# Two plain gathers per tile, a three-operation join, and three tiles joined by GpSimd

## What was changed

The gather that adds is replaced by a plain gather to a second place: `picked` gets a second half, and both gathers of a tile are issued one after the other. A join is now three operations: add the two rows, multiply by gb, add x. GpSimd does the joins of tiles 6, 7 and 11, tiles 6 and 7 after the last far gather and before the first near one, tile 11 after the last near gather. VectorE does the other nine; within the slot loop it does up to four operations in three slots instead of six in seven. The sync engine waits for the joins of either engine, and the store of tile 11 comes last.

```diff
@@ -63,8 +63,8 @@
 LATER_MIXES = EXPERTS - 2
 JOINS = NT + HALF
 GATHERS = 5
-GATHER_LEAD = 3
-JOIN_OPS = 2
+JOIN_OPS = 3
+POOL_JOINS = (6, 7, 11)
 DENSE_EARLY = 2
 NEAR_PIECES = [0, 2, 5, 8, 11]
 
@@ -129,7 +129,7 @@
 
 def joins_by(i):
 
-    return max(0, (i - 1) * 6 // 7)
+    return max(0, 4 * (i - 1) // 3)
 
 
 def cuts_before(q):
@@ -316,7 +316,7 @@
 
         we_raw = at("we_raw", [P, EXPERTS, KE, E], F32, h1_at)
         x_rows1 = at("x_rows1", [P, FREE, HALF, EW], F32, h1_at)
-        picked = at("picked", [P, JOINS, E], F32, v_at)
+        picked = at("picked", [P, FREE, JOINS, E], F32, v_at)
         we_hi = at("we_hi", [P, KE, EXPERTS, O], F32R, kv_at)
         we_lo = at("we_lo", [P, KE, EXPERTS, O], F32R, kv_at + 16384)
         slot_rows = at("slot_rows", [P, HELD_SLOTS, EW], F32, q_at)
@@ -472,6 +472,8 @@
         y_stored = [sem(f"y_stored{i}") for i in range(SLOT_OUT)]
         gathered = [sem(f"gathered{i}") for i in range(GATHERS)]
         join_step, joined_set, joined_done, row1_again = sem("join_step"), sem("joined_set"), sem("joined_done"), sem("row1_again")
+        pool_joined = sem("pool_joined")
+        vector_joins = [j for j in range(JOINS) if j not in POOL_JOINS]
         bias_in, bias_step, bias_set = sem("bias_in"), sem("bias_step"), sem("bias_set")
         wo_scaled, we_in = sem("wo_scaled"), sem("we_in")
         we_t, we_hi_set, we_lo_set = sem("we_t"), sem("we_hi_set"), sem("we_lo_set")
@@ -584,8 +586,11 @@
 
             def store_joined(j):
 
-                sp.wait_ge(joined_set, j + 1)
-                sp.dma_start(out_tiles[:, j, :], picked[:, j, :]).then_inc(joined_done, 16)
+                if j in POOL_JOINS:
+                    sp.wait_ge(pool_joined, POOL_JOINS.index(j) + 1)
+                else:
+                    sp.wait_ge(joined_set, vector_joins.index(j) + 1)
+                sp.dma_start(out_tiles[:, j, :], picked[:, 0, j, :]).then_inc(joined_done, 16)
 
             def store_mixed(d):
 
@@ -607,12 +612,13 @@
             for j in range(joins_by(SLOTS1 - 1) // JOIN_OPS, in_slots):
                 store_joined(j)
             store_mixed(1)
-            for j in range(in_slots, NT + 1):
+            for j in range(in_slots, NT):
                 store_joined(j)
             store_mixed(2)
-            for j in range(NT + 1, JOINS):
+            for j in range(NT, JOINS - 1):
                 store_joined(j)
             store_mixed(3)
+            store_joined(JOINS - 1)
             sp.wait_ge(joined_done, 16 * JOINS)
             sp.wait_ge(out_done, 16 * HALF)
 
@@ -899,7 +905,7 @@
                         slot_dram1, bass.IndirectOffsetOnAxis(ap=n_place_u[:, f, m:m + 1], axis=0),
                         x_rows1[:, f, m, :], None).then_inc(scattered1, 16)
 
-            def gather_first(j):
+            def gather(j):
 
                 if j == 0:
                     for i in range(SLOT_OUT):
@@ -911,17 +917,21 @@
                     pool.wait_ge(gathered[j % GATHERS], 32 * (j // GATHERS))
                 i = j % NT
                 rows, place = (y_dram, r_place_u) if j < NT else (y_dram1, n_place_u)
-                pool.indirect_dma_start(picked[:, j, :], None, rows,
-                                        bass.IndirectOffsetOnAxis(ap=place[:, 0, i:i + 1], axis=0)).then_inc(gathered[j % GATHERS], 16)
-
-            def gather_second(j):
-
-                pool.wait_ge(gathered[j % GATHERS], 32 * (j // GATHERS) + 16)
-                i = j % NT
-                rows, place = (y_dram, r_place_u) if j < NT else (y_dram1, n_place_u)
-                pool.indirect_dma_start(picked[:, j, :], None, rows,
-                                        bass.IndirectOffsetOnAxis(ap=place[:, 1, i:i + 1], axis=0),
-                                        compute_op=ALU.add).then_inc(gathered[j % GATHERS], 16)
+                for f in range(FREE):
+                    pool.indirect_dma_start(
+                        picked[:, f, j, :], None, rows,
+                        bass.IndirectOffsetOnAxis(ap=place[:, f, i:i + 1], axis=0)).then_inc(gathered[j % GATHERS], 16)
+
+            def pool_join(j):
+
+                done = 3 * NT + FREE + 2 * POOL_JOINS.index(j)
+                pool.wait_ge(gathered[j % GATHERS], 32 * (j // GATHERS + 1))
+                pool.tensor_tensor(picked[:, 0, j, :], picked[:, 0, j, :], picked[:, 1, j, :], ALU.add).then_inc(rows_step, 1)
+                pool.wait_ge(rows_step, done + 1)
+                pool.tensor_tensor(picked[:, 0, j, :], picked[:, 0, j, :], mod_rows0[:, 1, :] if j < NT else mod_rows1[:, 0, :],
+                                   ALU.mult).then_inc(rows_step, 1)
+                pool.wait_ge(rows_step, done + 2)
+                pool.tensor_tensor(picked[:, 0, j, :], picked[:, 0, j, :], acc[:, j, :], ALU.add).then_inc(pool_joined, 1)
 
             inverse_deviation2(0)
             inverse_deviation2(1)
@@ -939,11 +949,11 @@
             for m in range(HALF):
                 scatter_again(m)
             for lo, hi in ((0, NT), (NT, JOINS)):
-                for j in range(lo, hi + GATHER_LEAD - 1):
-                    if j < hi:
-                        gather_first(j)
-                    if j >= lo + GATHER_LEAD - 1:
-                        gather_second(j - GATHER_LEAD + 1)
+                for j in range(lo, hi):
+                    gather(j)
+                for j in POOL_JOINS:
+                    if lo <= j < hi:
+                        pool_join(j)
 
 
         @block.tensor
@@ -2331,13 +2341,16 @@
 
             def join_part(j, k):
 
+                first, second, o = picked[:, 0, j, :], picked[:, 1, j, :], 2 * vector_joins.index(j)
                 if k == 0:
                     dve.wait_ge(gathered[j % GATHERS], 32 * (j // GATHERS + 1))
-                    nc.vector.tensor_tensor(picked[:, j, :], picked[:, j, :], row_of["gb0" if j < NT else "gb1"],
-                                            ALU.mult).then_inc(join_step, 1)
+                    nc.vector.tensor_tensor(first, first, second, ALU.add).then_inc(join_step, 1)
+                elif k == 1:
+                    dve.wait_ge(join_step, o + 1)
+                    nc.vector.tensor_tensor(first, first, row_of["gb0" if j < NT else "gb1"], ALU.mult).then_inc(join_step, 1)
                 else:
-                    dve.wait_ge(join_step, j + 1)
-                    nc.vector.tensor_tensor(picked[:, j, :], picked[:, j, :], acc[:, j, :], ALU.add).then_inc(joined_set, 1)
+                    dve.wait_ge(join_step, o + 2)
+                    nc.vector.tensor_tensor(first, first, acc[:, j, :], ALU.add).then_inc(joined_set, 1)
 
             def join(j):
 
@@ -2401,12 +2414,13 @@
             mix(1, {}, range(2 * DENSE_EARLY, EXPERTS))
             finish(1)
             hidden2_lo(3)
-            for j in range(joins_by(SLOTS1) // JOIN_OPS, NT):
-                join(j)
-            mix(2, {3: (NT,)})
+            mix(2, {})
             finish(2)
-            mix(3, {3: (NT + 1, NT + 2), 5: (NT + 3,)})
+            join(NT)
+            mix(3, {3: (NT + 1,), 5: (NT + 2,)})
             finish(3)
+            if JOINS - 1 not in POOL_JOINS:
+                join(JOINS - 1)
 
 
 # ---- launch: one core; inputs and outputs as the reference has them ----
```

## The program it belongs to

```python
x = x + ga * attention(layernorm(x) * (1 + ca) + sa)
h = layernorm(x) * (1 + cb) + sb
top_vals, top_idx = top_k(h @ gate_w.T, 2)
w = softmax(top_vals)
y_all = einsum('td,eod->teo', h, expert_w) + expert_b
y_sel = take_along_axis(y_all, top_idx[:, :, None], axis=1)
out = x + gb * sum(y_sel * w[:, :, None], axis=1)
```

## Baseline

| what | us |
|---|---|
| median of 3 runs (lowest, highest) | 895.49 (895.3, 895.76) |
| the profiled execution's own time | 897.63 |
| its span in the profile | 895.8 |
| PE / DVE / ACT / POOL busy | 867.2 / 738.1 / 541.0 / 331.2 |
| first far gather starts on POOL | 845.39 |
| last far gather starts, busy 1.54 | 869.93 |
| first near gather starts | 875.50 |
| last store issued | 893.38 |

### Profiler output for the unedited kernel

How to read it: one execution, slowest core, us unless ns; L and a number is a source line. 1 busy time by engine, 2 the same in 40 slices (tenths; PEclk the granted TensorE clock), 3 DMA queues, 4 the chain that set the end, 5 groups by cost and what they waited for, 6 DMA issues and landing times.

```text
span 895.8 us, 16944 instructions
## 1 busy us (share of the span) xinstructions
PE 867.2 (97%) x5399; PEld 769.9 (86%) x5399; DVE 738.1 (82%) x1680; ACT 541.0 (60%) x1239; POOL 331.2 (37%) x397
## 2 busy tenths in 40 slices
PE   5999999999999999999999999999999999999995
PEld 5778888888888888888888988999898888889884
DVE  6687888888888888878878888888888989888656
ACT  4477666666666666664566666666666666666450
POOL 4454222222222222231434444444422223576574
PEclk9999999999999999999999999999999999999999
DMA  7000620000000000210000000000000000452594
GB/s 247 7 12 12 225 74 14 12 12 12 12 12 12 12 12 12 78 35 7 1 25 13 14 12 13 13 12 13 13 13 13 13 12 19 131 186 72 176 241 110
DMA packets 37833, 43.29 MB, mean 48 GB/s; under 512 B 3092, under 2 KB 35382, under 8 KB 37686
## 3 DMA queue, kind: packets, MB, share of 16 engines
q1 hardware_dynamic: 34248, 36.10, 12.7%
q0 software_dynamic: 3456, 6.34, 2.9%
q10 hardware_dynamic: 64, 0.02, 0.0%
HBM read 32.18 MB, written 15.33 MB: 53 GB/s over the span
## 4 chain that ended last, share of the span: by engine, by line
PE 87%; DVE 4%; DMA 3%; POOL 2%; ACT 2%; issue 1%; SPq 0%; POOLq 0%; DVEq 0%; ACTq 0%
PE ps_t L1080 13%; PE ps_s L969 8%; PE ps_s L973 8%; PE ps_s L970 8%; PE ps_o L961 7%; PE ps_o L965 7%; PE ps_o L962 7%; PE ps_m L969 3%; PE ps_m L973 3%; PE ps_m L970 3%; PE ps_m L961 3%; PE ps_m L965 3%; PE ps_m L962 3%; PE ps_o L1090 1%; DMA picked<-slot_out_dram,r_place_u 1%
## 5 line engine op out<-in xcount | busy, mean ns | idle before, releaser
L1437 ACT ACTIVATE pt_hi<-ps_t 128x512 fp32r<-128x512 f32 (+2 forms) x320 | 171.0, 534 | 124.3 <-PE ps_t L1080 123.9
L1487 ACT ACTIVATE probs<-ps_s,neg_max 128x128 f32<-128x128 f32 (+7 forms) x256 | 190.1, 743 | 79.6 <-DVE neg_max L1860 77.2
L1869 DVE TENSOR_TENSOR pt_lo<-ps_t,pt_hi 128x512 fp32r<-128x512 f32 (+2 forms) x320 | 192.5, 602 | 12.9 <-ACT pt_hi L1437 9.0
L1860 DVE TENSOR_REDUCE neg_max<-ps_s 128x1 f32<-128x128 f32 (+7 forms) x256 | 192.5, 752 | 3.7
L719 POOL TENSOR_TENSOR q_lo<-raw,q_hi 128x512 fp32r<-128x512 f32 x60 | 77.4, 1290 | 310.9 <-ACT q_hi L1437 310.8
L1080 PE MATMUL ps_t<-ident,probs 128*128 128x128 f32 x1152 | 188.6, 272 | 0.9 <-DVE pt_lo L1869 0.9
L1080 PEld LDWEIGHTS ps_t<-ident,probs 128*128 128x128 f32 x1152 | 141.8, 141 | 20.6 <-DVE pt_lo L1869 4.9
L969 PE MATMUL ps_s<-k_hi,q_hi 128*128 128x512 f32 (+2 forms) x354 | 148.5, 420 | 2.4 <-ACT probs L1487 2.4
L1907 DVE SCALAR_TENSOR_TENSOR acc<-ps_m,rsum,acc 128x256 f32<-128x256 f32 x256 | 111.4, 477 | 16.2 <-PE ps_m L973 15.6
L973 PE MATMUL ps_s<-k_hi,q_lo 128*128 128x512 f32 (+2 forms) x354 | 123.4, 349 | 0.0
L1854 DVE TENSOR_TENSOR ps_s<-ps_s,mask 128x128 f32<-128x128 f32 x256 | 75.7, 296 | 57.1 <-PE ps_s L973 49.6
(11 more groups left out here) (331 smaller groups left out, 1715.3 us busy)
## 6 DMA issues: line engine op xcount, KB each, us to landing
slot_out_dram<-y_slot SPq DMA_DIRECT2D x38, 128.0 KB, 2.4
wq_raw<-in_L_attn_wq_dram SPq DMA_DIRECT2D x32, 128.0 KB, 2.4
wo_raw<-in_L_attn_wo_dram SPq DMA_DIRECT2D x32, 128.0 KB, 2.0
wkv_raw<-in_L_attn_wkv_dram SPq DMA_DIRECT2D x2, 1024.0 KB, 6.5
acc<-in_L_attn_x_dram SPq DMA_DIRECT2D x2, 1024.0 KB, 16.0
we_raw<-in_L_ffn_expert_w_dram SPq DMA_DIRECT2D x1, 2048.0 KB, 8.8
slot_rows_dram<-in_L_attn_x_dram SPq DMA_DIRECT2D x1, 1950.0 KB, 16.7
out_dram<-picked SPq DMA_DIRECT2D x12, 128.0 KB, 3.0
```

What stands on the lines that cost most here:

```text
L1437: return nc.scalar.activation(dst, src, ACT.Copy, scale=scale)
L1487: nc.scalar.activation(probs[par][:, prob_offset(i):prob_offset(i) + w], ps_s[:, i % 2, col:col + w], ACT.Exp, bias=neg_max[:, par, i:i + ...
L1860: nc.vector.tensor_reduce(neg_max[:, par, i:i + 1], ps_s[:, i % 2, col:col + w], AXIS_X, ALU.max, negate=True).then_inc(max_set, 1)
L1869: nc.vector.tensor_tensor(pt_lo[:, q % PT, lo:CH], ps_t[:, q % 2, lo:CH], pt_hi[:, q % PT, lo:CH].bitcast(F32), ALU.subtract).then_inc(pt_ ...
```

## On the chip

The edit hardly moved the run time (-0.43%).

The kernel after takes 892.98 us (median of 13 runs, 891.24 to 895.16); the kernel before took 897.27 us on the same chips (13 runs). The ratio is 0.9957, with an interval of 0.9945 to 0.9969 (the two medians alone divide to 0.9952): faster by 0.43%, which is 3.9 us of 895.49 (2.8 to 4.9). The two profiled spans, 895.8 and 891.4 us, differ by 4.4 us.

What follows compares the result with a forecast made beforehand. The end was taken to hang on last slot store, near gathers, joins and last store: store issued near 888.6 plus 2.4 us gives near 891 against 895.8, a 4.8 us gain. Predicted 890.7 us, range 888.3 to 893.2.

Steps and rivals of the forecast that it cites:

- The premise that TensorE was no longer the limit in the last 50 us: Last 50 us: the end hangs on last slot store, near gathers, VectorE's joins and mixes, and last store, not on TensorE.
- Far gathers over at about 866: Far gathers on GpSimd: eight pairs shrink from 26 us (845.4 to 871.5) to about 21 us, ending about 866.
- VectorE's waits for them mostly gone: Slot loop: rows landing sooner take most of VectorE's 7.5 us of waits, of which only 1.6 us reached TensorE.
- The slot loop was to end perhaps 1.5 us sooner: End of the slot loop: perhaps 1.5 us sooner, with its last store landing near 872.5.
- GpSimd's joins of tiles 6 and 7 done near 871: Between far and near gathers: six GpSimd operations of 736 ns, about 5 us with issue, done near 871 to 872, just hidden.
- Last slot stored near 872.5: End of the slot loop: its last store lands near 872.5, against 874.5 before.
- near gathers from 873, last issue 882, landing 885.8: Near gathers start 2.5 us sooner; eight plain issues of 1.28 us; last lands near 885.8 against 890.3 before.
- GpSimd's join of tile 11 behind it (2.5 us): After the last near landing: three GpSimd operations of 736 ns with waits, 2.5 us; store issued near 888.6.
- VectorE was forecast to end near 888: End of the kernel: VectorE's extra operation for three near tiles and its mix end near 888.
- The slower outcome that was feared: Slot loop: quicker gathers crowd slot stores, near gathers start 2 us later, end about 897.5; chance of slower 0.04.

## Afterwards

### Why the prediction was right in direction and wrong in what sets the end

The main cause of the gain is the plain gather. Before, each second row was added by the gather itself, which held GpSimd for 1.58 us; a plain gather holds it for 0.95 us and waits for no partner. With plain gathers and every join back on VectorE the kernel took 0.9968 times the time before (0.9955 to 0.998); with the adding gathers put back and GpSimd's joins kept it took 1.0018 (1.0008 to 1.0027). In the profiles the stretch from VectorE's first mix operation to the end is 51.95 us with adding gathers and GpSimd's joins, 46.91 us in the kernel after and 46.80 us with plain gathers and no join on GpSimd. Of the first step, 3.1 us lie ahead of the last store. The other 1.9 us come behind it: with adding gathers GpSimd ends its join of tile 11 so late that its own end, 4.25 us after that join, becomes the end of the program. With plain gathers and every join on VectorE GpSimd's end plays no part.

One part is not shown. The order in which VectorE takes the near joins changed too and was never tried alone. With this order, adding gathers and GpSimd's joins the last store came 1.45 us sooner than before in the profiles, while the time was 1.0018 of before.

- Forecast: 4.8 us gained (890.7 from 895.49, range 888.3 to 893.2). Measured: 0.43%, 3.9 us of 895.49 (2.8 to 4.9), so the direction was right and the size about 0.9 us too large. The kernel before itself ran at 897.27 us beside the kernel after; on that level 0.9957 is 893.4 us, just above the range, while the median 892.98 lies just inside it. The profiled spans differ by 4.4 us. The sum came this close because two of its terms were off in opposite directions, as told below: that part is luck.
- The premise that TensorE was no longer the limit in the last 50 us: wrong for both kernels. TensorE stood in the chain that ended last until 868.9 before and until 877.6 after.
- Far gathers over at about 866, VectorE's waits for them mostly gone: right. They end at 865.21, and the 7.5 us of waits are zero. The slot loop was to end perhaps 1.5 us sooner: it was 1.8 us in the profiles (ScalarE's last slot output starts at 868.10 instead of 869.87).
- GpSimd's joins of tiles 6 and 7 done near 871, just hidden behind the last slot store: right (done at 870.93, while the store landed near 870.6 and the first near gather started at 871.59). With these joins on VectorE the near gathers started no more than 0.13 us sooner, counted from the same mark.
- Last slot stored near 872.5, near gathers from 873, last issue 882, landing 885.8: the gathers come 1.4 to 2 us sooner than that. They start at 871.59, the last is issued at 880.56 and has landed at 883.85. The mis-sized term is the landing of the last slot's store, which was taken at about its old length: it took 2.0 us instead of 4.0. It took 4.1 and 4.4 us in the two kernels whose far gathers add and 1.8 to 2.5 us in the five whose far gathers are plain and over by then. That the far gathers' traffic is the reason fits all eight profiles; nothing else was varied to show it.
- The step that failed: that this landing and GpSimd's join of tile 11 behind it (2.5 us) set the last store at 888.6. GpSimd was done at 886.30, 2.45 us behind the landing and so nearly as forecast, but VectorE ended at 888.74 and the last store, which comes behind VectorE's last dense tile, was issued at 889.15. The landing came 2 us sooner than forecast and the last store 0.5 us later: the end had passed to TensorE and then to VectorE, which works without a pause for the last 11.1 us. VectorE was forecast to end near 888, its price without what GpSimd beside it costs.
- What was mis-sized there is GpSimd's help, 1.3 us of VectorE's time that it gave and took at once. Its join of tile 11 takes three operations (1.3 us) off VectorE and slows VectorE's join of tile 10, which runs beside it, from about 1.3 to 2.6 us. With tile 11 on VectorE instead, the last stretch of VectorE was 11.00 us instead of 11.10, and the time 0.9956 of before. The joins of tiles 6 and 7 are 2.5 us of VectorE's work, but work that fits into its waits for TensorE: put back, they delayed the mix by 0.24 us. The three tiles on GpSimd are worth nothing that can be measured (0.9957, 0.9961, 0.9956 and 0.9968 with three, one, two and no tiles on GpSimd, the intervals overlapping).
- The slower outcome that was feared, quick gathers that crowd the slot stores, did not come: the stretch from the last slot output to the first near gather became shorter, 3.5 us instead of 5.6.

That VectorE and GpSimd stand in each other's way is stated by the Trainium skill, SBUF — State Buffer, section "Who interferes with whom": a VectorE instruction with two SBUF inputs contends with a GpSimd instruction that reads SBUF. The trace agrees: VectorE's join of tile 10, with both inputs in SBUF, took 0.83 to 0.96 us an operation instead of 0.42 beside GpSimd, while two mix operations with one of two tensor inputs in PSUM kept their 0.48 us at 869.71 and 870.11 beside GpSimd's join of tile 7.

### What to carry to other kernels

Where gathers feed a chain, compare the adding gather with two plain ones and an operation on an engine that has idle time: here the plain pair was 0.6 us shorter on the issuing engine and waited for no partner. Before work is moved to GpSimd, see in the trace what VectorE does at that moment; here two-input operations on SBUF side by side saved nothing, and 2.5 us of work that fell into VectorE's waits cost 0.24 us where it was. When a chain is shortened, look for the engine that ends second: here VectorE ended 2.4 us after the chain that had been shortened, and set the end. And when runs are compared by their ends, see in each what sets the end: in three of these it was not the last store.

### What the runs showed of the hardware that was not expected

- The adding gather is dearer in transfers as well. From 845 to 896 us the software queue moved 3.15 MB in both kernels, with 12 adding and 12 plain gathers in 2304 packets and 32.4% of the 16 engines' time, with 24 plain ones in 1152 packets and 21.8%. All these gathers move the same rows.
- An engine's end has a price of its own. In the three kernels where GpSimd ended last, the span ended 4.24 to 4.25 us behind its last two-input operation, over a DRAIN of 4.83 to 4.84 us that begins with that operation; in the kernel before it ended 2.4 us behind the issue of the last store.
- The slowing goes both ways. At 868.34 GpSimd's first operation for tile 7 took 0.97 us instead of 0.73 while VectorE's, begun at 868.29, kept its 0.42; at 883.90 VectorE's took 0.96 while GpSimd's, begun at 883.85, kept its 0.72. Of the two pairs it is each time the one that began 0.05 us later that is slow.
- A two-input operation on 128x256 f32 took GpSimd 736 ns in the kernel before, and VectorE 0.42 us. The Trainium skill, GPSIMD Engine Reference, section 4.1 "Engine selection", has such operations about twice as slow on GpSimd; the trace has 1.75 times, somewhat less.
